# Edges of a block in the bucket sort of a graph layer: 2000 consecutive ones, or 16 columns of a layout with 1600 per partition

## The diff under test

The loads of `src`, `dst` and the weights put other edges in a partition. Before, partition p holds edges 1600p to 1600p + 1599, and block k is columns 16k to 16k + 15 of all partitions. After, block k holds edges 2000k to 2000k + 1999, 16 consecutive ones per partition. Nothing else is touched; EP is 125 and BLOCK is 16.

```diff
-                sp.dma_start(srci[:, :], T.src.rearrange("(p c) -> p c", p=EP)).then_inc(src_loaded, 16)
-                sp.dma_start(dsti[:, :], T.dst.rearrange("(p c) -> p c", p=EP)).then_inc(dst_loaded, 16)
-                sp.dma_start(wraw[:, :], T.ew.rearrange("(p c) -> p c", p=EP)).then_inc(w_loaded, 16)
+                sp.dma_start(srci[:, :].rearrange("p (k j) -> p k j", j=BLOCK),
+                             T.src.rearrange("(k p j) -> p k j", p=EP, j=BLOCK)).then_inc(src_loaded, 16)
+                sp.dma_start(dsti[:, :].rearrange("p (k j) -> p k j", j=BLOCK),
+                             T.dst.rearrange("(k p j) -> p k j", p=EP, j=BLOCK)).then_inc(dst_loaded, 16)
+                sp.dma_start(wraw[:, :].rearrange("p (k j) -> p k j", j=BLOCK),
+                             T.ew.rearrange("(k p j) -> p k j", p=EP, j=BLOCK)).then_inc(w_loaded, 16)
```

## The computation

```python
x_n = (h - mean) * (bn_gamma / jnp.sqrt(var + EPS)) + bn_beta     # h: layer norm of x
x_n = jax.nn.elu(x_n)
h = x_n @ W.T + b
h = h.reshape(N, B, F_OUT).transpose(1, 0, 2).reshape(B * N, F_OUT)   # B = 4 bands
msgs = edge_val[:, None] * h[edge_col]                            # edge_col is dst
out = jax.ops.segment_sum(msgs, edge_row, num_segments=N)         # edge_row is src
x = x + out
```

## The kernel as it stood

| what | before |
|---|---|
| median of 3 runs | 4287.1 us |
| the profiled execution, its own time | 4287.0 us |
| the profiled execution, its span | 4285.1 us |
| PE, DVE, ACT, POOL busy | 84%, 56%, 34%, 43% |
| hardware DMA queue (loads and stores) | 66588 packets, 66.36 MB |
| software DMA queue (GpSimd's) | 91408 packets, 247.90 MB |
| POOL `rows` gathers, L1125, x1764 | 1734.6 us busy |

### Its profile

One profiled execution on the slowest core, in us unless ns is written; L12 is line 12 of the kernel. 1 busy time (PEld: TensorE's weight loads), 2 busy tenths in 40 slices (PEclk: granted clock), 3 DMA queues, 4 the chain that ended last, 5 costly groups with the idle time before them and its releaser, 6 DMA issues.

```text
span 4285.1 us, 59742 instructions
## 1 busy us (share of the span) xinstructions
PE 3603.4 (84%) x20614; PEld 3206.9 (75%) x20614; DVE 2419.6 (56%) x5444; ACT 1461.4 (34%) x2233; POOL 1846.9 (43%) x1901
## 2 busy tenths in 40 slices
PE   3766666666654858999999999999999999999999
PEld 3666666666653627888888888888888888888888
DVE  6555555555549944555555555555555555555555
ACT  0000000000004614444444444444444444444446
POOL 0000000000011067666666666666666666666650
PEclk9777777777775968999999999999999999999999
DMA  1000000000006253333333333333333333333330
GB/s 56 4 3 3 3 3 3 3 3 3 3 26 217 105 169 102 103 98 98 98 97 99 99 98 98 98 98 97 99 98 98 98 98 97 99 97 99 98 88 8
DMA packets 158283, 317.86 MB, mean 74 GB/s; under 512 B 47866, under 2 KB 92694, under 8 KB 157868
## 3 DMA queue, kind: packets, MB, share of 16 engines
q0 software_dynamic: 91408, 247.90, 19.8%
q1 hardware_dynamic: 66588, 66.36, 5.0%
HBM read 270.06 MB, written 44.06 MB: 73 GB/s over the span
## 4 chain that ended last, share of the span: by engine, by line
PE 56%; DVE 3%; issue 2%; POOL 2%; ACT 2%; ACTq 0%; DMA 0%; SPq 0%; DVEq 0%; POOLq 0%
PE z L1135 24%; PE agg L1144 16%; PE o L1135 12%; PE o L1210 2%; POOL rows L1125 2%; DVE y L1418 1%; ACT h_hi L1265 1%; DVE xl L1334 1%; PE tr L1157 1%; ACT bucket_sums L1221 1%; DVE pick L1298 1%; PE tr L1167 1%; PE tr L1165 0%; DVE m_stats L1316 0%; DVE m_mv L1325 0%
## 5 line engine op out<-in xcount | busy, mean ns | idle before, releaser
L1125 POOL DMA_INDIRECT rows<-node_table,table_row_i x1764 | 1734.6, 983 | 1053.2 <-PE agg L1144 582.1
L1144 PE MATMUL agg<-rows,pick 128*128 128x256 f32 x3528 | 995.0, 389 | 127.7 <-ACT bucket_sums L1221 62.5
L1264 ACT ACTIVATE act_f<-z,vec_cols 128x512 f32<-128x512 f32 (+1 forms) x800 | 616.1, 770 | 1257.8 <-PE z L1135 1257.8
L1407 DVE TENSOR_TENSOR h_lo<-act_f,h_hi 128x512 fp32r<-128x512 f32 (+1 forms) x800 | 545.4, 682 | 883.0 <-ACT h_hi L1265 882.0
L1144 PEld LDWEIGHTS agg<-rows,pick 128*128 128x128 f32 x3528 | 640.5, 192 | 272.4 <-issue 100.6
L475 PE MATMUL ps_cells<-values,bucket_oh 125*98 125x97 f32 x3200 | 507.7, 350 | 361.7 <-DVE values L359 361.7
L475 PEld LDWEIGHTS ps_cells<-values,bucket_oh 125*98 125x98 f32 x3200 | 488.4, 264 | 374.4 <-DVE values L359 205.0
L1265 ACT ACTIVATE h_hi<-z,vec_cols 128x512 fp32r<-128x512 f32 (+1 forms) x800 | 610.2, 763 | 0.0
L524 POOL DMA_INDIRECT edge_lists<-runs,run_idx x100 | 96.6, 966 | 1164.2 <-DVE run_idx L375 1051.8
L1298 DVE TENSOR_SCALAR pick<-iota,own,weight 128x128 f32<-128x128 f32 x1764 | 551.3, 346 | 30.9 <-issue 22.2
L1135 PE MATMUL o<-wo_hi,h_hi 128*128 128x256 f32 x1568 | 506.5, 323 | 0.6 <-DVE y L1418 0.6
(11 more groups left out here) (152 smaller groups left out, 4821.6 us busy)
## 6 DMA issues: line engine op xcount, KB each, us to landing
rows<-node_table,table_row_i POOLq DMA_INDIRECT x1764, 2.8
ln_x<-in_x_dram SPq DMA_DIRECT2D x24, 512.0 KB, 4.2
message_sum<-ln_x POOLq DMA_DIRECT2D x24, 512.0 KB, 4.8
node_table<-table_rows SPq DMA_DIRECT2D x24, 512.0 KB
y<-message_sum SPq DMA_DIRECT2D x24, 512.0 KB, 4.2
out_dram<-y SPq DMA_DIRECT2D x24, 512.0 KB, 3.8
act_f<-in_L_ffn_W_dram SPq DMA_DIRECT2D x8, 512.0 KB, 4.1
act_f<-in_L_ffn_Wo_dram SPq DMA_DIRECT2D x4, 512.0 KB, 3.9
```

Source lines behind the costliest of these rows:

```text
L1125: pool.indirect_dma_start(rows[:, c, :], None, T.table[0:T.N, :], bass.IndirectOffsetOnAxis(ap=table_rowi[:, g % 2, n:n + 1], axis=0)) \
L1144: pe.matmul(agg[:, 0:D], pick[:, c, :], rows[:, c, :], start=(c == 0), stop=(c == CH - 1)) \
L1264: act.activation(act_f[:, b, 0:w], z[b][:, 0:w], ACT.Relu, bias=shift, scale=col)
L1407: dve.tensor_tensor(h_lo[layer - 1][:, e % 2, m, 0:w], act_f[:, b, 0:w], h_hi[layer - 1][:, e % 2, m, 0:w].bitcast(F32), ALU.subtract) \
```

## Expected

The prediction took the first loads, then VectorE, to set the pace at the start, and TensorE in the last stage. Loads +184 us, loop and gathers 0: 4287 + 184 = 4471 us, predicted as 4470 us, range 4365 to 4630 us.

## On the chip

The kernel needs nearly the same time, 0.41% more.

| what | before | after |
|---|---|---|
| median of 5 runs | 4287.19 us | 4306.65 us |
| lowest to highest | 4284.35 to 4291.04 | 4303.41 to 4307.34 |
| ratio, 95% interval | | 1.0041 [1.0027, 1.0056] |
| span of the profiled execution | 4285.1 us | 4301.6 us |
| hardware DMA queue | 66588 packets, 66.36 MB | 103713 packets, 66.36 MB |

What follows compares the result with a forecast made beforehand.

Steps and rivals of the forecast that it cites:

- the place: Three input loads ahead of the sort: all of the delay falls there and stays on the path, since stages follow behind barriers.
- the loop keeps its length: Sort loop: as many blocks of the same shape and sources random either way, so no change in its time.
- gathers in ascending order are worth 0: Last stage: gathers read the table in ascending order, but TensorE is busy 2494 of 2585 us, so counted 0.
- the price of a piece on its engine: Input loads: 31 ns for each 64 B piece, giving 78 us an array and 233 us for three.
- the sum of +184 us: Loop start: about 257 us in place of 72.67 after the slower loads, all of it added to 4287 us.
- 2,500 pieces per engine: Input loads: 12,500 pieces an array, carried by five engines of sixteen, as the DMA's three tenths busy suggested.
- 31 ns for a piece of 64 B: Input loads: estimated from 35 ns each for last-stage hardware queue packets of 0.7 KB on average.
- that the weights, the third array, end the last wait ahead of the loop: Ahead of the loop: weights land near 255 us, after the ranking could have ended; loop starts at about 257 us.
- The way to the other side: Loads hide in 25 us, ascending gathers save 15 us: 4280 us; chances 0.04 faster by over 0.2%, 0.03 within 0.2%.

## Afterwards

### Why the prediction was right on the place and wrong on the size

**Main cause of the outcome.** Each of the three input arrays now comes in 12,500 pieces of 64 B in place of 125 of 6,400 B, which takes 17.7 us an array (2,500 pieces on each of five engines, one every 7.06 ns), on the path of VectorE ahead of the sort's loop. VectorE gets the sources 10.8 us later (38.79 in place of 28.03 us) and then waits 8.52 us for the destinations, where before it did not wait. The loop starts 19.4 us later, and the kernel is 19.5 us slower. With small pieces but every edge in its old place the kernel took 4307.78 us, 20.2 us above before, so the order of the edges has no part in it. With the ranking work put ahead of the wait for the destinations the loop started 11.1 us later than before and the kernel was 11.1 us slower. In the changed kernel and its four variants (the two named, one with pieces of 128 B, one with the destinations loaded by a second queue), the time from the arrival of the sources to the loop, less the wait for the destinations, is 44.7 to 44.8 us; before the change it is 44.64 us. Nothing but the two waits moved the start.

**Right: the place.** The prediction put the whole effect on the loads ahead of the sort, and said that what is lost there is lost at the end, since the stages stand behind barriers. The delay was 19.4 us at the first cell base, 18.6 us at the last, and 16.5 us at the end of the span.

**Right: the loop keeps its length** (1174.7 us before, 1173.9 us after), **and gathers in ascending order are worth 0.** The finished sums of the last stage take 2643.5 us from the first to the last before and 2643.2 us after. Between the loop's start and the first finished sum lie 1476.9 us before and 1474.3 us after, 2.6 us less; but the kernel with the old order and small pieces has 1475.0 us and the one with the ranking ahead 1477.9 us, so this is scatter and not a gain by the order.

**Wrong: the price of a piece on its engine, and with it the sum of +184 us.** The prediction's term was 2,500 pieces on each of five engines at 31 ns, 78 us an array. Measured were 2,500 pieces on each of five engines at 7.06 ns, 17.7 us an array. The count was right and the price 4.4 times too high.

- *"2,500 pieces per engine", five engines of sixteen: right.* The kernel before moved rows of 6,400 B from 30 to 36 us at 31.9% of sixteen engines, 5.1 at a time, and its loads of the destinations and the weights each ended with five packets of 4 bytes. In the changed kernel five pieces start every 7 ns, and each load ends with five such packets. Its 7.8 packets in flight are not 7.8 engines, since neighbours on one engine overlap. The Trainium skill's page DMA: Bandwidth & Descriptors, section Why a DMA increments its semaphore by 16 and not by 1, says that the number of engines is the largest up to 16 that divides the outermost sizes of both sides; 125 partitions give five. The traces agree for 6,400 B rows and for small pieces: the semaphore of each of these loads got five updates behind its last packets.
- *31 ns for a piece of 64 B: wrong, in two steps.* First, the size. The 35 ns that it was taken from are a mean of unlike packets: in the DMA records of that stretch 512 packets of 144 B took 15.1 ns each and 1,024 of 1,024 B took 48.4 ns (the other 96 are of 4 B). A piece of 64 B took 11.0 ns, so this step is a factor of 2.8. Second, the time of a packet was taken for the time from one packet to the next on its engine. That was 7.06 ns, because each piece started about 4 ns before the one ahead of it was done; a further factor of 1.56. The overlap is in the kernel before too, where it hardly counts: its 6,400 B rows took 244 or 245 ns, and from 30 to 40 us most of them started 240 or 241 ns after the one ahead on their engine.

A view of the kernel before would have settled the first step. In the first 12 us there are small loads, and the DMA view of 7.5 to 11.9 us reads

```profile
DMA packets 625, 0.07 MB, mean 15 GB/s; under 512 B 525, under 2 KB 624, under 8 KB 625
## 3 DMA queue, kind: packets, MB, share of 16 engines
q1 hardware_dynamic: 625, 0.07, 10.3%
```

which is 10.3% of 16 x 4.4 us = 7.25 us for 625 packets, 11.6 ns each at 0.1 KB. With that price and no overlap an array takes 29 us and the loop starts about 42 us later, an estimate; that is still twice the measured delay. With 4 ns of overlap taken off it is 19 us an array and about 22 us.

**Wrong in consequence: that the weights, the third array, end the last wait ahead of the loop.** With arrays of 78 us the weights would have come at 255 us and ended the wait. At 17.7 us they came at 74.4 us, with 17.6 us to spare, hidden behind the ranking work. So the path runs through the first array and the wait for the second, and the third costs nothing. A sum with the measured price, sources at 38.8 us and destinations at 56.7 us, then 35.4 us of VectorE's work, gives 92 us and +19 us. The way to the other side that the prediction named, with sixteen engines and 10 ns a piece, had 25 us for all three arrays, which would have hidden them; they took 53 us, on five engines.

### What to carry to other kernels

When a load is cut into small pieces, settle the number of engines and the time per piece on one engine separately. Packets in flight are not engines: here 7.8 were in flight on five. A DMA view of some 40 ns shows how many pieces start per period, and the packets of 4 bytes at a load's end count its engines. The price is the time from one piece to the next on an engine, taken at the nearest piece size, and not the time that a packet is on record, and not a mean over packets of unlike sizes. Then walk the loads along their consumer one by one: only the arrays that the engine reaches before they land cost anything. Here the third was free, the second's wait of 8.5 us went away by moving work that needs only the first array ahead of it, and an array in 128 B pieces came in a third less time than in 64 B ones. A sort block may take its edges in either order; neither the scatter of the runs nor gathers that TensorE already hides notice it.

### What the runs showed of the hardware

- All these loads of 125 partitions went over five engines, in long rows or small pieces. In pieces of 64 B a load went at one piece per 1.41 ns (45 GB/s), whether one queue or two issued them, and in pieces of 128 B at one per 1.88 ns (68 GB/s).
- On one engine the next packet started about 4 ns before the one ahead was done: a piece of 64 B took 11.0 ns and one started every 7.06 ns, a piece of 128 B took 13.0 ns (43.2% of 16 x 8 us for 4,250) and one started every 9.41 ns, a row of 6,400 B before the change took 244 or 245 ns and one started mostly every 240 or 241 ns. The Trainium skill's page DMA: Bandwidth & Descriptors, section Why small descriptors are slow (HBM only), gives a fixed overhead of about 3 cycles a packet beside one per 32 B; an estimate from it is 5 cycles for 64 B and 7 for 128 B, a ratio of 1.40. The measured ratio of the rates is 1.33, somewhat below it, and that of the packets' own times 1.18.
- The issue of a load sat on the queue while the load before it was being moved: the second load's issue took 17.67 us and the third's 17.86 us, against 0.28 and 0.34 us with long rows. With the second load on the other queue the third's issue took 34.06 us.
- Sharing the rate between two queues delayed the array that was needed first: the sources ended VectorE's wait at 56.03 us in place of 38.79 us.
